# A MetaFormer block's last stage by 512 tokens, with the shared weights stationary and the gathered rows added first

## The chip, the cores and the metric

The kernel runs on one NeuronCore of one Trainium2 chip. The metric is the device time of one execution in microseconds, lower is better. The engines are PE (TensorE, matmuls), DVE (VectorE), ACT (ScalarE), POOL (GpSimd) and SP (SyncE, which here only issues DMAs).

## The reference

Input `x` has 512 channels and 64 x 64 pixels, that is N = 4096 tokens of C = 512. Two residual blocks follow each other:

```python
x = x + conv_attention(layernorm(x))        # qkv, 3x3 depthwise conv, rotary, 7x7 neighbourhood attention
t = tokens(x)
tn = layernorm(t)
# routed part: softmax router over 64 experts, top 6 of each token, at most CAP tokens an expert
# shared part, two shared experts of width 256 side by side (512 hidden units):
shared_out = (silu(tn @ Wg) * (tn @ Wu)) @ Wd / 2
t = t + shared_out + sum_over_6(gate * expert_row)
```

All is fp32. The change concerns the last two lines alone.

## The kernel before

The program has five stages one behind the other, each a block in which every engine has its own program and the engines meet at semaphores: layer norm and angle tables; qkv, convolution and rotary; attention and routing (it writes `x1_d`, the tokens after the first residual, and `tn_d`, their normed form, to HBM, 128 tokens a tile); `expert_blocks` (it writes the rows of all experts to `rows_d`, and loads the shared weights `up` [128, 4, 1024] and `down` [128, 4, 512] into SBUF); and `shared_and_combine`, which the change rewrites.

`shared_and_combine` works on NT = 32 tiles of 128 tokens, in pairs. Buffers are double, one for even and one for odd tiles. `pipeline` (L988) writes the order of PE, ACT and DVE by hand: `first`, then `step(j, s)` for every tile in a loop in registers, then `last`. For one tile:

- SP loads `tn` (L1289) and `x1` (L1291). The token load waits for the turn of the tile two before (`tn_turned`), the x1 load for the shared add of the tile two before (`shared_in`).
- PE turns the tokens with four transposes into one PSUM bank, `ps_x` (`turn_tokens`, L1317). ACT copies it to `tnT` (L1372).
- PE makes gate and up (`go_up`, L1326): `tnT` is stationary, the weights are moving, so the hidden units come out token by token. ACT takes the silu (L1378), DVE multiplies it by up (`gated`, L1441).
- As the down product contracts over hidden units, PE turns `h` with four transposes into `ps_h` (`turn_hidden`, L1335), and ACT copies it to `hT` (L1384). PE makes the down product (`go_down`, L1343).
- DVE works out which rows of `rows_d` the tile's six experts wrote (`place_rows`, L1424 to L1433, nine small operations for each tile). POOL then issues six indirect DMAs, the gathers (L1302), into `got`.
- DVE combines (`combine`): half the down product plus x1 (L1449), and then the six gathered rows, each times its gate (L1453).
- ACT stores the tile (L1388).

A step of PE is turn_hidden(s-1), go_up(s), turn_tokens(s+1), go_down(s-1). A step of DVE is gated(s), combine(s-1), place_rows(s+1):

```python
def step(j, s):
    gated(j, s)
    combine(j, s - 1)
    place_rows(j, s + 1)
```

Each matmul of 128x512 in fp32 appears as two in the trace, so the four of one product are x8 there. `wait(eng, sem, value)` waits only for a value above 0; `Chain` makes DVE wait for its own operation before. In the profile's names buffer numbers are left out, so `x1` reads `x`, and `ps_x_` and `tn` are this stage's.

Of the kernel before, what the change touches and what calls it, by code (L numbers as in the profile page):

```python
# [5 lines left out]
i32 = mybir.dt.int32  # L6
u32 = mybir.dt.uint32
ALU = mybir.AluOpType
# [17 lines left out]
E = 64  # L26
# [1232 lines left out]
def shared_and_combine(nc, up, down, tn_d, x1_d, rows_d, out, k_sb, gates, experts_of, slots_of, starts):  # L1259

    tn_v, x1_v, out_v = (a.rearrange("(t p) c -> t p c", p=P) for a in (tn_d, x1_d, out))
    one_tile = lambda a, t: a[bass.ds(t, 1), :, :].rearrange("a p n -> (a p) n")
    PAIRS = NT // 2
    with ExitStack() as ctx:
# [3 lines left out]
        tn = [sb(f"tn_{s}", [P, C]) for s in range(2)]  # L1268
        x1 = [sb(f"x1_{s}", [P, C]) for s in range(2)]
        got = [[sb(f"got{s}{c}", [P, C]) for c in range(TOPK)] for s in range(2)]  # L1270
        place = [sb(f"place{s}", [P, TOPK], i32) for s in range(2)]
        gate = [sb(f"gate{s}", [P, TOPK]) for s in range(2)]
        chosen, slot, row, spare_row = sb("chosen_", [P, TOPK, E]), sb("slot_", [P, TOPK]), sb("row_", [P, TOPK]), sb("spare_row", [P, 1])
        tnT, sg, h, hT, o = [[sb(f"{n}{s}", [P, C]) for s in range(2)] for n in ("tnT_", "sg_", "h_", "hT_", "o")]
        ps_x, ps_h = ps("ps_x_"), ps("ps_h_")
        ps_g, ps_u, ps_y = [[ps(f"{n}{s}") for s in range(2)] for n in ("ps_g_", "ps_u_", "ps_y_")]
        tn_in, x1_in, rows_in, stored = [[sem(f"{n}{s}") for s in range(2)] for n in ("tn_in", "x1_in", "rows_in", "stored")]
        setup, placed, tn_turned, tn_copied, up_done, silu_done, h_done, h_turned, h_copied, down_done, shared_in, dve_steps, done = [
            sem(n) for n in ("setup", "placed", "tn_turned", "tn_copied", "up_done", "silu_done", "h_done", "h_turned", "h_copied",
                             "down_done", "shared_in", "dve_steps", "done")]  # L1280
        passed = sem("passed")

        with nc.Block() as block:  # L1283
            @block.sync
            def _(sp):
                def turn(j):
                    for s in range(2):
                        wait(sp, tn_turned, 2 * j + s - 1)
                        sp.dma_start(tn[s][:, :], one_tile(tn_v, 2 * j + s)).then_inc(tn_in[s], 16)  # L1289
                        wait(sp, shared_in, 2 * j + s - 1)  # L1290
                        sp.dma_start(x1[s][:, :], one_tile(x1_v, 2 * j + s)).then_inc(x1_in[s], 16)  # L1291

                turns(sp, PAIRS, turn)

            @block.gpsimd
            def _(pool):
                def turn(j):
                    for s in range(2):
                        pool.wait_ge(placed, 2 * j + s + 1)
                        settled(pool, passed)  # L1300
                        for c in range(TOPK):
                            nc.gpsimd.indirect_dma_start(out=got[s][c][:, :], out_offset=None, in_=rows_d,  # L1302
                                                         in_offset=bass.IndirectOffsetOnAxis(place[s][:, c:c + 1], 0)).then_inc(rows_in[s], 16)

                turns(pool, PAIRS, turn)

            @block.tensor
            def _(pe):
                ident = k_sb[:, K_ID:K_ID + P]

                def turn_tokens(j, i):
                    t = 2 * j + i
                    pe.wait_ge(tn_in[i % 2], 16 * (j + i // 2 + 1))
                    wait(pe, tn_copied, t)
                    for c in range(CC):
                        at = slice(c * P, (c + 1) * P)
                        last = nc.tensor.transpose(ps_x[:, at], tn[i % 2][:, at], ident)  # L1317
                    last.then_inc(tn_turned, 1)

                def go_up(j, s):  # L1320
                    t = 2 * j + s
                    pe.wait_ge(tn_copied, t + 1)
                    wait(pe, h_done, t - 1)
                    for bank, at in ((ps_g[s], 0), (ps_u[s], SH)):
                        for c in range(CC):
                            last = nc.tensor.matmul(bank[:, :], tnT[s][:, c * P:(c + 1) * P], up[:, c, at:at + SH], start=c == 0, stop=c == CC - 1)  # L1326
                        last.then_inc(up_done, 1)

                def turn_hidden(j, i):
                    t = 2 * j + i  # L1330
                    pe.wait_ge(h_done, t + 1)
                    wait(pe, h_copied, t)
                    for c in range(SC):
                        at = slice(c * P, (c + 1) * P)
                        last = nc.tensor.transpose(ps_h[:, at], h[i % 2][:, at], ident)  # L1335
                    last.then_inc(h_turned, 1)

                def go_down(j, i):
                    t = 2 * j + i
                    pe.wait_ge(h_copied, t + 1)  # L1340
                    wait(pe, shared_in, t - 1)
                    for c in range(SC):
                        last = nc.tensor.matmul(ps_y[i % 2][:, :], hT[i % 2][:, c * P:(c + 1) * P], down[:, c, :], start=c == 0, stop=c == SC - 1)  # L1343
                    last.then_inc(down_done, 1)

                def first():
                    turn_tokens(0, 0)
                    go_up(0, 0)
                    turn_tokens(0, 1)

                def step(j, s):
                    turn_hidden(j, s - 1)
                    go_up(j, s)
                    turn_tokens(j, s + 1)
                    go_down(j, s - 1)

                def last(j):
                    turn_hidden(j, 0)
                    go_up(j, 1)
                    go_down(j, 0)  # L1360
                    turn_hidden(j, 1)
                    go_down(j, 1)

                pipeline(pe, 2, PAIRS, first, step, last)

            @block.scalar
            def _(act):
                def copy_tokens(j, i):
                    t = 2 * j + i
                    act.wait_ge(tn_turned, t + 1)  # L1370
                    wait(act, up_done, 2 * t - 2)
                    nc.scalar.activation(tnT[i % 2][:, :], ps_x[:, :], ACT.Copy).then_inc(tn_copied, 1)  # L1372

                def silu(j, s):
                    t = 2 * j + s
                    act.wait_ge(up_done, 2 * t + 1)
                    wait(act, h_done, t - 1)
                    nc.scalar.activation(sg[s][:, :], ps_g[s][:, :], ACT.Silu).then_inc(silu_done, 1)  # L1378

                def copy_hidden(j, i):  # L1380
                    t = 2 * j + i
                    act.wait_ge(h_turned, t + 1)
                    wait(act, down_done, t - 1)
                    nc.scalar.activation(hT[i % 2][:, :], ps_h[:, :], ACT.Copy).then_inc(h_copied, 1)  # L1384

                def store(j, i):
                    act.wait_ge(done, 2 * j + i + 1)
                    act.dma_start(one_tile(out_v, 2 * j + i), o[i % 2][:, :]).then_inc(stored[i % 2], 16)  # L1388

                def first():  # L1390
                    copy_tokens(0, 0)
                    silu(0, 0)
                    copy_tokens(0, 1)

                def step(j, s):
                    copy_hidden(j, s - 1)
                    silu(j, s)
                    copy_tokens(j, s + 1)
                    if not (isinstance(j, int) and j == 0):
                        store(j, s - 2)  # L1400

                def last(j):
                    copy_hidden(j, 0)
                    silu(j, 1)
                    store(j, -1)
                    copy_hidden(j, 1)
                    store(j, 0)
                    store(j, 1)

                pipeline(act, 2, PAIRS, first, step, last)  # L1410
                for s in range(2):
                    act.wait_ge(stored[s], 16 * PAIRS)

            @block.vector
            def _(dve):
                link = Chain(dve, dve_steps)
                nc.vector.tensor_scalar(spare_row[:, :], k_sb[:, K_P:K_P + 1], float((NB - 1) * P), None, ALU.add).then_inc(setup, 1)
                dve.wait_ge(setup, 1)

                def place_rows(j, i):  # L1420
# [163 lines left out]
```

## Time and profile before

| | |
|---|---|
| median of 3 runs | 3179.8 us (3172.03 to 3186.11) |
| the profiled execution, its time | 3186.92 us |
| its span, first to last instruction | 3185.3 us |
| mean granted clock of TensorE | 0.908 |
| busy over the span: PE, DVE, ACT, POOL | 2693.6, 1654.3, 862.4, 1209.8 us |
| mean DMA rate | 135 GB/s |

The shares over the span are a mean over five stages. The stage that is changed fills the last 380 us, from the first token load at 2805.70 us on, and is read by itself. Times in the rows are us from the span's start.

### The profile page before, as it was taken

The numbers are of one execution on the slowest core, as the hardware profiler recorded it, in microseconds if no ns is written. First come the engines' busy times: TensorE is split into PE (matmuls) and PEld (weight loads), VectorE is DVE, ScalarE is ACT, GpSimd is POOL, SyncE is SP. The second block draws the span as 40 slices with busy tenths as digits, with TensorE's granted clock in tenths as the row PEclk, the third lists the DMA queues.
The fourth block names the chain that finished last, engine by engine and source line by source line (L and its number), as shares of the span: only waits on it lengthen the run. The fifth ranks groups of instructions, "written<-read, shape, count | busy, mean of one in ns | idle before, by whom it ended". The sixth has DMA issues, their size and how long they took to land. (4 is left out here: it accounts for less than half of the span.)

```text
span 3185.3 us, 39949 instructions
## 1 busy us (share of the span) xinstructions
PE 2693.6 (85%) x9851; PEld 1388.0 (44%) x9852; DVE 1654.3 (52%) x2663; ACT 862.4 (27%) x1895; POOL 1209.8 (38%) x1007
## 2 busy tenths in 40 slices
PE   6574664665488999985799999999999999989998
PEld 2232332233255666553344444444444444444443
DVE  7499999999147666767111111111111111147777
ACT  2331222222354444440122222222222222211111
POOL 5444665530014444447322222222222222135565
PEclk8897787787699888986899999999999999999999
DMA  3303022122633333311665444366445454556665
GB/s 123 99 20 66 33 56 72 43 66 76 184 115 109 109 109 109 109 60 40 227 209 198 145 152 152 131 205 211 149 148 190 155 185 160 192 179 211 210 215 187
DMA packets 173736, 430.67 MB, mean 135 GB/s; under 512 B 31955, under 2 KB 55763, under 8 KB 163156
## 3 DMA queue, kind: packets, MB, share of 16 engines
q1 hardware_dynamic: 92244, 257.40, 25.1%
q0 software_dynamic: 45696, 107.22, 11.8%
q10 hardware_dynamic: 35712, 65.03, 5.3%
q8 instruction: 42, 0.69, 0.1%
q14 instruction: 42, 0.34, 0.0%
HBM read 304.34 MB, written 125.21 MB: 135 GB/s over the span
## 5 line engine op out<-in xcount | busy, mean ns | idle before, releaser
L1146 PE MATMUL ps_u<-w,xT 128*128 x1728 | 782.2, 595 | 1.5 <-DVE xT L1237 1.5
L452 DVE SCALAR_TENSOR_TENSOR acc<-raw,tp,acc 128x4096 f32<-128x4096 f32 x96 | 632.6, 6599 | 37.2 <-ACT acc L407 34.2
L1241 DVE TENSOR_TENSOR h<-sg,ps_u 128x256 f32<-128x256 f32 x216 | 90.9, 421 | 1046.4 <-ACT sg L1203 1046.4
L1098 POOL DMA_INDIRECT xg<-tn_d,ids x216 | 215.4, 997 | 825.1 <-PE ps_x L1130 588.3
L1146 PEld LDWEIGHTS ps_u<-w,xT 128*128 128x128 f32 x1728 | 313.1, 191 | 315.2 <-issue 315.1
L1164 PE MATMUL ps_y<-w,hT 128*128 x864 | 406.6, 593 | 1.5 <-ACT hT L1198 1.5
L354 PE MATMUL ps_q<-xn,wt 128*128 128x512 f32 x768 | 333.6, 595 | 28.5 <-DMA tp<-in_taps 28.5
L1302 POOL DMA_INDIRECT got<-rows_d,place x192 | 210.4, 1096 | 201.8 <-DVE place L1433 142.9
L354 PEld LDWEIGHTS ps_q<-xn,wt 128*128 128x128 f32 x768 | 146.5, 191 | 212.9 <-issue 183.5
L1210 ACT ACTIVATE y<-ps_y 128x512 f32<-128x512 f32 x216 | 129.0, 597 | 387.7 <-PE ps_y L1164 387.7
L362 PE MATMUL ps_r<-acc,k_sb 128*128 128x512 f32 x128 | 77.1, 769 | 180.4 <-DVE acc L452 180.4
L938 POOL DMA_INDIRECT ids_d<-token,row_to x192 | 191.2, 996 | 54.8 <-issue 54.2
L1203 ACT ACTIVATE sg<-ps_u 128x256 f32<-128x256 f32 x216 | 82.7, 383 | 445.8 <-PE ps_u L1146 445.8
L1164 PEld LDWEIGHTS ps_y<-w,hT 128*128 128x128 f32 x864 | 147.4, 191 | 105.4 <-issue 105.4
L792 DVE CUSTOM_DVE_ANT_0 score<-ps_s,mask 128x308 f32<-128x308 f32 x256 | 112.4, 475 | 142.0 <-PE ps_s L639 115.7
L482 POOL TENSOR_TENSOR rot<-acc,cs 128x4096 f32<-128x4096 f32 x8 | 94.6, 11821 | 231.0 <-DVE acc L452 154.4
L1130 PEld LDWEIGHTS ps_x<-k_sb,xg 128*128 128x128 f32 x864 | 108.1, 141 | 142.6 <-issue 113.5
L751 ACT ACTIVATE probT<-ps_t 110x768 f32<-110x768 f32 x128 | 103.1, 806 | 205.3 <-PE ps_t L648 205.3
L1091 POOL DMA_DIRECT2D ids<-ids_d x216 | 118.8, 550 | 95.6 <-issue 57.4
L1237 DVE COPY xT<-ps_x 128x512 f32<-128x512 f32 x216 | 147.5, 683 | 14.4 <-PE ps_x L1130 14.4
L1130 PE MATMUL ps_x<-k_sb,xg 128*128 128x128 f32 x864 | 130.2, 273 | 28.2 <-DMA xg<-tn_d,ids 28.2
L1453 DVE SCALAR_TENSOR_TENSOR o<-got,gate,o 128x512 f32<-128x512 f32 x192 | 144.8, 754 | 13.7 <-DMA got<-rows_d,place 4.1
(185 smaller groups left out, 3483.9 us busy)
## 6 DMA issues: line engine op xcount, KB each, us to landing
w<-in_experts SPq DMA_DIRECT2D x64, 1536.0 KB, 8.3
rows_d<-y ACTq DMA_DIRECT2D x216, 256.0 KB, 3.1
qk_d<-rot SPq DMA_DIRECT2D x8, 2048.0 KB, 6.6
k<-qk_d SPq DMA_DIRECT2D x8, 1792.0 KB, 12.9
v<-v_win SPq DMA_DIRECT2D x64, 220.0 KB
rows_d<-zero SPq DMA_DIRECT2D x10, 1024.0 KB, 4.5
xc<-in_x SPq DMA_DIRECT2D x8, 1024.0 KB, 5.3
q<-qk_d SPq DMA_DIRECT2D x8, 1024.0 KB, 8.9
```

The lines of the kernel that those rows point to most:

```text
L354: last = nc.tensor.matmul(ps_q[n % 4][:, :], wt[s][:, c, :], xn[:, c, n * CH:(n + 1) * CH], start=c == 0, stop=c == CC - 1)
L452: nc.vector.scalar_tensor_tensor(acc[s][:, :, :], raw[s][:, dy:dy + IMG, dx:dx + IMG], tp[s][:, t:t + 1], acc[s][:, :, :], ALU.mult, ALU.a ...
L938: nc.gpsimd.indirect_dma_start(out=ids_d, out_offset=bass.IndirectOffsetOnAxis(row_to[r % 2][:, c:c + 1], 0), in_=token[r % 2][:, :], in_o ...
L1091: pool.dma_start(ids[s][:, :], ids_d[bass.ds(row, P), :]).then_inc(ids_in[s], 16)
L1098: nc.gpsimd.indirect_dma_start(out=xg[s][:, :], out_offset=None, in_=tn_d, in_offset=bass.IndirectOffsetOnAxis(ids[s][:, :], 0)).then_inc( ...
L1130: last = nc.tensor.transpose(ps_x[i % 2][:, at], xg[s][:, at], ident)
L1146: last = nc.tensor.matmul(ps_u[s % 2][:, :], xT[s % 2][:, c * P:(c + 1) * P], w[:, bass.ds(slot, 1), c * 2 * F:(c + 1) * 2 * F].rearrange( ...
L1164: last = nc.tensor.matmul(ps_y[i % 2][:, :], hT[i % 2][:, c * P:(c + 1) * P], w[:, bass.ds(slot, 1), UP + c * C:UP + (c + 1) * C].rearrang ...
L1210: nc.scalar.activation(y[i % R][:, :], ps_y[i % 2][:, :], ACT.Copy).then_inc(y_copied, 1)
L1237: nc.vector.tensor_copy(xT[i % 2][:, :], ps_x[i % 2][:, :]).then_inc(x_copied, 1)
L1302: nc.gpsimd.indirect_dma_start(out=got[s][c][:, :], out_offset=None, in_=rows_d, in_offset=bass.IndirectOffsetOnAxis(place[s][:, c:c + 1], ...
L1453: add = nc.vector.scalar_tensor_tensor(o[s][:, :], got[s][c][:, :], gate[s][:, c:c + 1], o[s][:, :], ALU.mult, ALU.add)
```

## The change

`shared_and_combine` is written anew, without loops in registers.

- Tokens go in eight groups of 512 (four tiles). Four turned tiles fill `tnT` [128, 4, 512]; gate and up for 128 hidden units (index f, four of them) take the weights as the stationary operand and the 512 tokens as the moving one. So the hidden units come out channel-major, as the down product wants them: `turn_hidden`, `ps_h`, `h` and ACT's copy of it are gone. The number of matmuls and their sizes stay.
- The order of PE: step n = 4g + f makes gate and up of (g, f), turns tile n + 4 for the next group, and makes the down product of tile n - 4.
- Placement is done for four tiles at once, on 128 x 1536, in the DVE step with f = 1, for the group after.
- DVE adds the six gathered rows onto x1 first (`add_rows`, for tile n - 2), and then half the down product (`add_shared`, for tile n - 4). `tn`, `x1`, `o` and `got` have four buffers each. Gathers wait for the adds of the tile four before.
- Stores are issued by SP, not ACT, in one written order with both loads.

```diff
             @block.sync
             def _(sp):
-                def turn(j):
-                    for s in range(2):
-                        wait(sp, tn_turned, 2 * j + s - 1)
-                        sp.dma_start(tn[s][:, :], one_tile(tn_v, 2 * j + s)).then_inc(tn_in[s], 16)
-                        wait(sp, shared_in, 2 * j + s - 1)
-                        sp.dma_start(x1[s][:, :], one_tile(x1_v, 2 * j + s)).then_inc(x1_in[s], 16)
-
-                turns(sp, PAIRS, turn)
+                def load_normed(t):
+                    wait(sp, tn_turned, t - 3)
+                    sp.dma_start(tn[t % 4][:, :], tn_v[t, :, :]).then_inc(tn_in[t % 4], 16)
+
+                def load_x1(t):
+                    wait(sp, gathered, t - 3)
+                    sp.dma_start(x1[t % 4][:, :], x1_v[t, :, :]).then_inc(x1_in[t % 4], 16)
+
+                for t in range(4):
+                    load_normed(t)
+                for t in range(4):
+                    load_x1(t)
+                for t in range(4, 8):
+                    load_normed(t)
+                for t in range(NT):
+                    if t + 4 < NT:
+                        load_x1(t + 4)
+                    if t + 8 < NT:
+                        load_normed(t + 8)
+                    sp.wait_ge(done, t + 1)
+                    sp.dma_start(out_v[t, :, :], o[t % 4][:, :]).then_inc(stored[t % 4], 16)
...
             @block.tensor
...
+                def go_up(g, f):
+                    n = SC * g + f
+                    if f == 0:
+                        pe.wait_ge(tn_copied, TILES * (g + 1))
+                    wait(pe, silu_done, n - 1)
+                    for c in range(CC):
+                        last = nc.tensor.matmul(ps_g[n % 2][:, :], up[:, c, f * P:(f + 1) * P], tnT[g % 2][:, c, :], start=c == 0, stop=c == CC - 1)
+                    last.then_inc(gate_done, 1)
...
+                def go_down(t):
+                    g, i = divmod(t, TILES)
+                    pe.wait_ge(h_done, SC * (g + 1))
+                    wait(pe, done, t - 1)
+                    for f in range(SC):
+                        last = nc.tensor.matmul(ps_y[t % 2][:, :], hT[g % 2][:, f, i * P:(i + 1) * P], down[:, f, :], start=f == 0, stop=f == SC - 1)
                     last.then_inc(down_done, 1)
...
+                for t in range(TILES):
+                    turn_tokens(t)
+                for g in range(GROUPS + 1):
+                    for f in range(SC):
+                        if g < GROUPS:
+                            go_up(g, f)
+                        if g + 1 < GROUPS:
+                            turn_tokens(TILES * (g + 1) + f)
+                        if g > 0:
+                            go_down(TILES * (g - 1) + f)
...
             @block.vector
...
+                for n in range(SC * (GROUPS + 1)):
+                    g, f = divmod(n, SC)
+                    if g < GROUPS:
+                        hidden(n)
+                    if f == 1 and g + 1 < GROUPS:
+                        place_rows(g + 1)
+                    if 0 <= n - AHEAD < NT:
+                        add_rows(n - AHEAD)
+                    if g > 0:
+                        add_shared(n - SC)
```

How the change moves instructions, at the places that the prediction speaks of. First SP, in the loop of the stage before (two tiles); the stores are not among its rows, they are ACT's:

```order
L1289 DMA tn_0<-tn_d 128x512
L1291 DMA x1_0<-x1_d 128x512
L1289 ISA
L1289 DMA tn_1<-tn_d 128x512
L1291 DMA x1_1<-x1_d 128x512
```

And SP now, from the store of tile 0 to that of tile 3. The loads of `tn_1`, `tn_2` and `tn_3` are those of tiles 9, 10 and 11:

```order
L1307 DMA out_tok<-o_0 128x512
L1293 DMA x1_1<-x1_d 128x512
L1289 DMA tn_1<-tn_d 128x512
L1307 DMA out_tok<-o_1 128x512
L1293 DMA x1_2<-x1_d 128x512
L1289 DMA tn_2<-tn_d 128x512
L1307 DMA out_tok<-o_2 128x512
L1293 DMA x1_3<-x1_d 128x512
L1289 DMA tn_3<-tn_d 128x512
L1307 DMA out_tok<-o_3 128x512
```

The store of tile t-1 now stands ahead of the token load of tile t+8 in the same queue.

DVE now, in a step with f = 1 in the middle of the stage (`x_3` is the x1 buffer; the six adds are the two rows of L1418, the shared add is L1427):

```order
L1410 TENSOR_TENSOR hT<-sg,ps_u__1 128x512
L1395 TENSOR_TENSOR chosen_<-k_sb,experts_of 128x1536
L1397 TENSOR_TENSOR chosen_<-chosen_,starts 128x1536
L1398 TENSOR_REDUCE row_<-chosen_ 128x24
L1399 TENSOR_SCALAR fits_<-slots_of 128x24
L1400 TENSOR_TENSOR row_<-row_,slots_of 128x24
L1401 SCALAR_TENSOR_TENSOR row_<-row_,spare_row,fits_ 128x24
L1402 TENSOR_SCALAR place<-row_,spare_row 128x24
L1418 SCALAR_TENSOR_TENSOR o<-got,gates,x_3 128x512
L1418 SCALAR_TENSOR_TENSOR o<-got,gates,o 128x512 x5
L1427 SCALAR_TENSOR_TENSOR o<-ps_y__1,o 128x512
```

The placement of four tiles stands between the product of the hidden units and the adds; in the other three steps of a group its seven rows are missing.

PE now, in two steps of the middle of the stage:

```order
L1340 MATMUL ps_g__0<-tnT_1,up 128x512 x4
L1344 MATMUL ps_u__0<-tnT_1,up 128x512 x4
L1331 MATMUL ps_x__0<-k_sb,tn_0 128x128 x4
L1352 MATMUL ps_y__0<-down,hT_0 128x512 x4
L1340 MATMUL ps_g__1<-tnT_1,up 128x512 x4
L1344 MATMUL ps_u__1<-tnT_1,up 128x512 x4
L1331 MATMUL ps_x__1<-k_sb,tn_1 128x128 x4
L1352 MATMUL ps_y__1<-down,hT_0 128x512 x4
```

Against the five pieces of a tile before, the turn of hidden units is gone; the token turn stands between the up product and the down product.

## Rows read from the trace of the kernel before

**Rows 1.** Busy time by window: us, then busy and count of each engine, clock, DMA
```profile
2820.00:3155.00 335.00, 334.41 (x962) 159.74 (x960) 254.16 (x504) 54.33 (x91) 191.57 (x174) 1.00 0.65 204
```

**Rows 2.** Waits of PE from 2820 to 3164: total, times, longest
```profile
PE ps_h_ L1335 <- DVE h L1441: 0.4, 1, 0.4
```

**Rows 3.** Chain of waits, one tile of the steady part: start, us, what
```profile
2962.92 0.44 PE ps_x_ L1317 x4
2963.36 3.44 PE ps_y L1343 x8
2966.79 0.44 PE ps_h_ L1335 x4
2967.23 3.44 PE ps_g L1326 x8
2970.66 3.43 PE ps_u L1326 x8
```

**Rows 4.** Chain of waits, start of the stage
```profile
2805.70 2.60 DMA tn<-tn_d
...
2810.14 6.43 PE ps_g L1326 x8
```

**Rows 5.** Timeline of the stage's end: start, us, engine, line, idle before
```profile
3160.53 3.60 PE L1326 MATMUL ps_u<-up,tnT 128*128 128x512 f32 x8
...
3173.35 0.95 POOL L1302 DMA_INDIRECT got<-rows_d,place  x1 [0.30 <-issue]
3177.86 4.69 DVE L1453 SCALAR_TENSOR_TENSOR o<-got,gate,o 128x512 f32<-128x512 f32 x6 [4.12 <-DMA got<-rows_d,place]
```

**Rows 6.** The page's costliest groups: the products of the second stage, weights stationary
```profile
L354 PE MATMUL ps_q<-xn,wt 128*128 128x512 f32 x768 | 333.6, 595 | 28.5 <-DMA tp<-in_taps 28.5
```

**Rows 7.** Groups by form, 2780 to 3186: busy us, mean ns of one, idle before
```profile
L1302 POOL DMA_INDIRECT got<-rows_d,place x192 | 210.4, 1096 | 201.8 <-DVE place L1433 142.9 <-issue 58.9
L1453 DVE SCALAR_TENSOR_TENSOR o<-got,gate,o 128x512 f32<-128x512 f32 x192 | 144.8, 754 | 13.7 <-DMA got<-rows_d,place 4.1
L1326 PE MATMUL ps_g<-up,tnT 128*128 128x512 f32 x256 | 118.0, 605 | 0.7 <-ACT tnT L1372 0.7
...
L1449 DVE SCALAR_TENSOR_TENSOR o<-ps_y,x 128x512 f32<-128x512 f32 x32 | 22.1, 692 | 42.7 <-PE ps_y L1343 42.6
L1441 DVE TENSOR_TENSOR h<-sg,ps_u 128x512 f32<-128x512 f32 x32 | 22.0, 687 | 29.3 <-PE ps_u L1326 16.1 <-DVE place L1433 13.1
...
L1426 DVE TENSOR_TENSOR chosen_<-k_sb,experts_of 128x384 f32<-128x384 f32 x32 | 17.9, 560 | 3.6
...
L1433 DVE TENSOR_SCALAR place<-row_,spare_row 128x6 int32<-128x6 f32 x32 | 7.4, 231 | 1.1
...
L1430 DVE TENSOR_TENSOR row_<-row_,slot_ 128x6 f32<-128x6 f32 x32 | 5.3, 165 | 1.1
```

**Rows 8.** Timeline of SP's queue, one load of x1 (the tokens' is alike)
```profile
2956.56 0.33 SPq L1291 DMA_DIRECT2D x<-x_d  x1
```

**Rows 9.** DMA issues of the stage: count, KB each, median us to landing
```profile
tn<-tn_d SPq DMA_DIRECT2D x32, 256.0 KB, 4.5
x<-x_d SPq DMA_DIRECT2D x32, 256.0 KB, 3.6
out_tok<-o ACTq DMA_DIRECT2D x32, 256.0 KB, 2.2
```

**Rows 10.** Timeline of PE behind an idle of the stage before
```profile
2772.57 0.69 PE L1156 MATMUL ps_h<-k_sb,h 128*128 128x128 f32 x2 [7.28 <-issue]
2773.05 6.20 PE L1146 MATMUL ps_u<-w,xT 128*128 x8
```

**Rows 11.** Busy time by window at that idle and at the stage's start, as rows 1
```profile
2767.90:2772.60 4.70, 0.03 (x1) 0.03 (x1) 0.00 (x0) 0.00 (x0) 0.00 (x0) 0.50 0.63 235
2772.60:2778.10 5.50, 5.50 (x8) 2.42 (x9) 0.00 (x0) 0.38 (x1) 0.00 (x0) 0.50 0.51 191
...
2808.30:2815.60 7.30, 6.57 (x11) 3.07 (x12) 0.52 (x3) 0.60 (x1) 4.67 (x5) 0.50 0.74 231
```

More of the change, by code:

```diff
@@ L1267, in shared_and_combine @@
         ps = lambda n: ctx.enter_context(nc.psum_tensor(n, [P, CH], fp32))
[L1268 to L1280, printed above, removed]
@@ L1281, in shared_and_combine @@
-        passed = sem("passed")
+        tn, x1, o = [[sb(f"{n}_{s}", [P, C]) for s in range(4)] for n in ("tn", "x1", "o")]
+        got = [[sb(f"got{s}{c}", [P, C]) for c in range(TOPK)] for s in range(4)]
+        place = [sb(f"place{s}", [P, TILES * TOPK], i32) for s in range(2)]
+        chosen = sb("chosen_", [P, TILES * TOPK, E])
+        row, fits = sb("row_", [P, TILES * TOPK]), sb("fits_", [P, TILES * TOPK])
+        spare_row = sb("spare_row", [P, 1])
+        tnT = [sb(f"tnT_{s}", [P, CC, CH]) for s in range(2)]
@@ new lines, in shared_and_combine @@
+        sg = [sb(f"sg_{s}", [P, CH]) for s in range(2)]
+        hT = [sb(f"hT_{s}", [P, SC, CH]) for s in range(2)]
+        ps_x, ps_g, ps_u, ps_y = [[ps(f"{n}_{s}") for s in range(2)] for n in ("ps_x_", "ps_g_", "ps_u_", "ps_y_")]
+        tn_in, x1_in, rows_in, stored = [[sem(f"{n}{s}") for s in range(4)] for n in ("tn_in", "x1_in", "rows_in", "stored")]
+        tn_turned, tn_copied, gate_done, up_done, silu_done, h_done, down_done, gathered, done = [
+            sem(n) for n in ("tn_turned", "tn_copied", "gate_done", "up_done", "silu_done", "h_done", "down_done", "gathered", "done")]
@@ L1283, in shared_and_combine @@
+        placed, steps = sem("placed"), sem("dve_steps")
         with nc.Block() as block:
@@ L1295, in _ @@
+                for s in range(4):
+                    sp.wait_ge(stored[s], 16 * (NT // 4))
             @block.gpsimd
             def _(pool):
[L1297 to L1303, printed above, removed]
@@ L1305, in _ @@
-                turns(pool, PAIRS, turn)
+                for t in range(NT):
+                    g, i = divmod(t, TILES)
+                    pool.wait_ge(placed, g + 1)
+                    wait(pool, gathered, t - 3)
+                    for c in range(TOPK):
+                        at = i * TOPK + c
+                        nc.gpsimd.indirect_dma_start(out=got[t % 4][c][:, :], out_offset=None, in_=rows_d,
+                                                     in_offset=bass.IndirectOffsetOnAxis(place[g % 2][:, at:at + 1], 0)).then_inc(rows_in[t % 4], 16)
@@ L1318, in turn_tokens @@
                     last.then_inc(tn_turned, 1)
[L1320 to L1343, printed above, removed]
-                    last.then_inc(down_done, 1)
@@ L1346, in first @@
[L1346 to L1362, printed above, removed]
@@ L1364, in _ @@
-                pipeline(pe, 2, PAIRS, first, step, last)
+                def go_up(g, f):
[6 more added lines that the diff above has]
+                    last.then_inc(gate_done, 1)
+                    wait(pe, h_done, n - 1)
+                    for c in range(CC):
+                        last = nc.tensor.matmul(ps_u[n % 2][:, :], up[:, c, SH + f * P:SH + (f + 1) * P], tnT[g % 2][:, c, :], start=c == 0, stop=c == CC - 1)
+                    last.then_inc(up_done, 1)
@@ L1366, in _, with copy_tokens @@
             @block.scalar
             def _(act):
-                def copy_tokens(j, i):
-                    t = 2 * j + i
+                def copy_tokens(t):
+                    g, i = divmod(t, TILES)
                     act.wait_ge(tn_turned, t + 1)
[L1371 to L1410, printed above, removed]
@@ L1411, in _ @@
-                for s in range(2):
-                    act.wait_ge(stored[s], 16 * PAIRS)
+                    wait(act, up_done, SC * (g - 1))
+                    nc.scalar.activation(tnT[g % 2][:, :, i * P:(i + 1) * P], ps_x[t % 2][:, :].rearrange("p (c t) -> p c t", t=P), ACT.Copy).then_inc(tn_copied, 1)
+                for t in range(TILES):
+                    copy_tokens(t)
+                for g in range(GROUPS):
+                    for f in range(SC):
+                        n = SC * g + f
+                        act.wait_ge(gate_done, n + 1)
+                        wait(act, h_done, n - 1)
+                        nc.scalar.activation(sg[n % 2][:, :], ps_g[n % 2][:, :], ACT.Silu).then_inc(silu_done, 1)
+                        if g + 1 < GROUPS:
+                            copy_tokens(TILES * (g + 1) + f)
@@ L1436, in gated @@
[L1436 to L1451 removed]
+                link = Chain(dve, steps)
@@ new lines, in place_rows @@
+                def place_rows(g):
+                    at = slice(g * TILES * TOPK, (g + 1) * TILES * TOPK)
+                    if g >= 2:
+                        for t in range(TILES * (g - 2), TILES * (g - 1)):
+                            dve.wait_ge(rows_in[t % 4], 16 * TOPK * (t // 4 + 1))
+                    link(nc.vector.tensor_tensor(chosen[:, :, :], k_sb[:, K_IOTA:K_IOTA + E].unsqueeze(1).to_broadcast([P, TILES * TOPK, E]),
+                                                 experts_of[:, at].unsqueeze(2).to_broadcast([P, TILES * TOPK, E]), ALU.is_equal))
+                    link(nc.vector.tensor_tensor(chosen[:, :, :], chosen[:, :, :], starts[:, :].unsqueeze(1).to_broadcast([P, TILES * TOPK, E]), ALU.mult))
+                    link(nc.vector.tensor_reduce(row[:, :], chosen[:, :, :], AX.X, ALU.add))
+                    link(nc.vector.tensor_scalar(fits[:, :], slots_of[:, at], float(CAP), None, ALU.is_lt))
+                    link(nc.vector.tensor_tensor(row[:, :], row[:, :], slots_of[:, at], ALU.add))
+                    link(nc.vector.scalar_tensor_tensor(row[:, :], row[:, :], spare_row[:, :], fits[:, :], ALU.subtract, ALU.mult))
+                    nc.vector.tensor_scalar(place[g % 2][:, :], row[:, :], spare_row[:, :], None, ALU.add).then_inc(placed, 1)
+                    dve.wait_ge(placed, g + 1)
@@ new lines, in hidden, with add_rows @@
+                def hidden(n):
+                    g, f = divmod(n, SC)
+                    dve.wait_ge(silu_done, n + 1)
+                    dve.wait_ge(up_done, n + 1)
+                    wait(dve, down_done, TILES * (g - 1))
+                    nc.vector.tensor_tensor(hT[g % 2][:, f, :], sg[n % 2][:, :], ps_u[n % 2][:, :], ALU.mult).then_inc(h_done, 1)
+                def add_rows(t):
+                    dve.wait_ge(x1_in[t % 4], 16 * (t // 4 + 1))
+                    dve.wait_ge(rows_in[t % 4], 16 * TOPK * (t // 4 + 1))
+                    wait(dve, stored[t % 4], 16 * (t // 4))
+                    so_far = x1[t % 4]
@@ L1452, in combine @@
                     for c in range(TOPK):
-                        add = nc.vector.scalar_tensor_tensor(o[s][:, :], got[s][c][:, :], gate[s][:, c:c + 1], o[s][:, :], ALU.mult, ALU.add)
+                        add = nc.vector.scalar_tensor_tensor(o[t % 4][:, :], got[t % 4][c][:, :], gates[:, t * TOPK + c:t * TOPK + c + 1], so_far[:, :], ALU.mult, ALU.add)
+                        so_far = o[t % 4]
                         if c < TOPK - 1:
                             link(add)
-                    add.then_inc(done, 1)
@@ L1457, in combine @@
-                    dve.wait_ge(done, t + 1)
-                def first():
-                    place_rows(0, 0)
-                    gated(0, 0)
-                    place_rows(0, 1)
-                def step(j, s):
-                    gated(j, s)
-                    combine(j, s - 1)
-                    place_rows(j, s + 1)
-                def last(j):
-                    gated(j, 1)
-                    combine(j, 0)
-                    combine(j, 1)
-                pipeline(dve, 2, PAIRS, first, step, last, link, 2 * (TOPK - 1 + 7))
+                    add.then_inc(gathered, 1)
```

51 lines of the change are left out of this document (14 added, 37 removed).

## The prediction

> **What bounds the kernel now.** I read the stages by window first. From 2820 to 3155 us, nearly all of the last stage, PE is busy for 334.41 of 335.00 us at the full clock, DVE for 254 and POOL for 192 [rows 1]. The waits of PE in that stretch hold a single one, of 0.4 us [rows 2]: nothing but PE's own work sets the pace. The chain of waits shows the period of one tile as five pieces, turn of tokens 0.44, down 3.44, turn of hidden 0.44, gate 3.44, up 3.43: 11.18 us, with no gap [rows 3]. The stage starts when the first tokens land, 2.60 us after their issue; the first gate product runs at the low clock, 6.43 us instead of 3.60 [rows 4]. It ends behind DVE and POOL: the last up product closes at 3164.1, the last gather of the last tile starts only at 3173.35, the six adds at 3177.86, and the span closes at 3185.3 [rows 5], 21.2 us after that up product.
>
> **What is removed.** Products keep their number and size: 8 gate or up matmuls and 4 down matmuls of 512 columns for each tile's worth of work, at the 3.43 us of a group of four in rows 3. That the weights are now stationary and the tokens moving should change no duration: the first convolution's products (L354) run that way round, at a mean of 595 ns, and the gate products the other way, at 605 with the slow first ones among them [rows 6, 7]. The turn of hidden goes: 32 x 0.44 = 14.1 us on the bound engine. A step of PE becomes 10.74 us. The ACT copies behind it were off the path and are costed at nothing.
>
> **What moves, at the two ends.** The first gate product now needs four tiles turned instead of one. The first lands as before; the other three at about 1.3 us each (256 KB at the stage's some 200 GB/s, [rows 1]), then turn and copy: the fourth is ready 4.0 us later than the first was, at 2814.1. From there to the end of the last up product PE has 64 products of 3.43, 28 turns of 0.44 and 27 down products: 324.4 us, plus 0.8 where step 4 waits for a copy that no down product hides, plus 2 for the low clock at the start (2.8 before). That is 3141.3. Behind it, on DVE: hidden 0.8, adds of tile 29 4.7, shared add of 27 0.7, adds of 30, shared 28, adds of 31, shared 29: done at +17.2. The last down product waits for that one (it needs its PSUM buffer), closes at +20.8, then 0.7, and 2.7 for the store (as now from the end of the adds to that of the span [rows 5]): +24.2. The gathers are no longer in that tail, but the adds queue up in it. Without anything else the span would be 3165.5, 20 us less than now.
>
> **What is added: a wait of the token load.** This decides. PE turns tile t+8 in step t+4 of its new order, right behind that step's up product. SP's program puts the load of tile t+8 behind the store of tile t-1, because one queue now carries both in program order. The store waits for the shared add of tile t-1, the last thing DVE does in step t+3. The buffer itself has been free since step t, but the load can't be issued. So from the end of an up product to the tokens of the next step runs a chain: DVE hears of it 0.1, hidden 0.7, (placement), six adds 4.72 and 0.1 of gaps, shared add 0.7 [rows 7], SP starts 0.05 later and issues the store and x1 first, 0.33 each and a gap [rows 8], some 0.8, then the load's landing. PE wants it 10.74 after the up product, less 0.17 since it starts a piece ahead of the close of the one before: 10.6.
>
> The landing: now the token load takes a median of 4.5 us, x1 3.6 and the store 2.2 (on ACT's queue) [rows 9]; a load alone took 2.60 [rows 4]. Tokens are issued some 0.8 behind x1, and so land 1.7 later than x1 does. With one more transfer ahead in the same queue I bound it by 4.5 (it costs nothing) and 6.2 (as much again as x1 costs the tokens), and take 5.3, the middle, as a 2.2 us store is the lighter neighbour. The Trainium skill (DMA: Bandwidth & Descriptors, Issuing engines are not separate DMA queues) says that DMAs of all issuers share the same 16 engines and that the issuer only matters for issue time; by that the landing would stay at 4.5, and the sum would be 10 us less. No row here has a store in the loads' queue.
>
> The placement, now once for four tiles, in DVE's step with f = 1: its three wide operations take 0.56 at 384 elements, the smallest 0.17 at 6 [rows 7], so 1.03 ns per element, and 1536 elements are 1.75 us (a line that also gives 0.69 for 512, as L1449 has). Three of these, the small four at 0.8 (0.17 to 0.23 each) and gaps: 6.3 us; the upper bound, four times the row, gives 7.8. In all it is less DVE work than four small placements, but in one piece.
>
> So a plain step's chain is 0.1 + 0.7 + 4.8 + 0.7 + 0.05 + 0.8 + 5.3 = 12.4, which is 1.8 late, and one with the placement 18.7, 8.1 late. A stall falls behind the up product of its own step, so it gives the next chain that much more room. Per group of four steps: 8.1 - 0.2 behind the placement, 0.2 (the shared add now waits for its down product), 1.8 - 0.2, 0.2: 9.9 us. PE turns its last tokens in step 27, so there are six such groups, the first with 8.3 as tile 8 was loaded early: 8.3 + 5 x 9.9 = 57.8 us.
>
> **The clock behind each long stall.** The trace has one idle of PE in a busy stretch of nearly that length: 7.28 us before 2772.57. The granted clock is 0.50 (1.2 GHz) from 2767.9 on and for 5.5 us after work resumes, and eight matmuls take 6.20 us instead of 3.60 [rows 10, 11]. A stall of 7.9 us should do the same: half of 5.5, 2.8 us, six times, 16.8. It adds in full, since every piece from the stall to the next placement is on PE. Bounds: 0, and 3.7 as behind the stage's start, where the clock stayed low for 7.3 us [rows 11].
>
> **Other work.** POOL's six gathers take 1.10 each [rows 7] and 0.3 between them, 8.4 us a tile, under 10.74, and are now issued up to four tiles ahead, when the adds free their buffers: no wait. x1 is issued behind the same stores but is read three steps later. Stores moved from ACT to SP have nobody behind them but the loads counted above.
>
> **The sum.** 3165.5 + 57.8 + 16.8 = 3240.1 of span, against 3185.3: 54.8 more. The profiled execution took 3186.92, 1.6 above its span and 7.1 above the median of the runs, 3179.8. On the median: 3234.6.
>
> **Rivals.**
> - *Late, but lightly* (0.20): the same wait, with tokens at 4.5 and the clock kept. 3240.1 - 0.8 x 12 - 16.8 = 3213.7, so 3208. For it: a queue shared is no slower than two. Against it: the idle in rows 10.
> - *Late, and heavier* (0.12): landing 6.2 (+0.9 x 12), placement 7.8 (+1.5 x 6), clock low as at the start (+0.9 x 6): some 25 more, 3260. The gathers of a tile start just as the adds end, so they always fall on these loads.
> - *No change* (0.06): tokens land in 2.6 as the lone one did, and the clock holds. Then plain steps are on time and only placements stall, 5.4 x 6 = 32, which eats the 20 us and 12 more: 3192.
> - *The removed turns decide* (0.05), faster: the loads are in time. Then the span is 3165.5, and the time 3160. It decides once the chain is within 10.6 us, that is, with landings under 3.5 in a plain step and, in the placement step, with a placement of nearly nothing: only if DVE's wide operations ran several times faster than the line through rows 7. PE being the one busy engine [rows 1] speaks for it, the order of SP's program against.
>
> **How the numbers follow.** The forecast keeps 0.57. About 0.5% is what a measurement of this kernel can tell from no change, 16 us. Faster has the last rival, 0.05; within has the third and nothing else, 0.06; slower the rest, 0.89. The range runs from the light case with a little less landing, 3200, to the heavy one, 3260.
>
> **What would show it.** In the profile after: token turns (L1331) with an idle of PE before them that the waits give to the token load (or SP), six of 7 to 9 us and as many of 1 to 2; the placements on DVE at 1.7 to 1.8 us for each wide operation; PE pieces doubled behind each long idle and a clock at 0.5 there; PE's whole busy work 14 us less at the full clock; the last gather over long before the last down product. Wrong would be: no idle before L1331, tokens landing several us ahead of their turn, or a PE that waits for another thing, hidden or the gathers.

## The result and the profile after

The changed kernel takes 3233.53 us (median of 4 runs, 3213.06 to 3245.47) against 3182.95 for the kernel before in the same comparison (4 runs): 1.0149 times as long, 95% interval 1.0079 to 1.0218. It is slower, by 1.5%. The profiled execution is the longest of the four, 3245.47, with a span of 3243.8 us.

The two spans hold more than the change. The stage starts with its first token load, at 2805.7 us before [rows 4] and at 2817.1 now, though the program ahead of it is the same; in the profiles of this study that moment lies anywhere from 2804.4 to 2817.4. So what follows is read by the stage time, from that load to the end of the span: 379.6 us before, 426.7 now, 47.1 more.

From the first gate product to the end of the last up product, one window each (us; busy and count of PE, PEld, DVE, ACT, POOL; granted clock, DMA share, GB/s). The kernel before:

```profile
2810.10:3164.10 354.00, 353.37 (x1001) 168.32 (x1002) 261.67 (x516) 56.12 (x94) 203.37 (x186) 0.99 0.65 203
```

The changed kernel:

```profile
2824.30:3220.40 396.10, 343.80 (x841) 155.16 (x842) 209.19 (x281) 35.82 (x60) 198.97 (x192) 0.94 0.58 182
```

PE's work in this window shrank by 160 records and by 9.6 us of busy time (128 records are the removed turns; the other 32, turns and down products, now lie before or behind the window), and PE is idle for 52.3 us where it was idle for 0.6. DVE has 52 us less to do in this window and the DMA rate fell: nothing became a throughput bound. The waits of PE (total, times, longest), where rows 2 had one of 0.4:

```profile
PE ps_x__0 L1331 <- DMA tn<-tn_d: 46.8, 10, 7.4
PE ps_x__1 L1331 <- DMA tn<-tn_d: 10.7, 9, 2.2
PE ps_y L1164 <- ACT hT L1198: 1.6, 1, 1.6
PE ps_y__1 L1352 <- DVE o L1427: 1.5, 1, 1.5
PE ps_g__0 L1340 <- ACT tnT L1372: 1.4, 2, 0.7
PE ps_y__0 L1352 <- DVE o L1427: 1.0, 1, 1.0
```

57.5 us wait for tokens, 5.9 of them at the stage's start, as before. A wait "for a DMA" says little until one sees what the DMA waited for. The chain of waits shows it, through the step with the placement and the step behind it (start, us, what):

```profile
2982.42 2.99 DMA got<-rows_d,place
2985.41 1.75 DVE chosen_ L1395
...
2987.18 1.77 DVE chosen_ L1397
...
2988.97 1.76 DVE row_ L1398
...
2991.47 0.25 DVE place L1402
...
2991.74 0.76 DVE o L1418
...
2996.35 0.70 DVE o L1427
...
2997.06 0.34 SPq L1307
...
2997.44 0.43 SPq L1293
...
2998.23 4.53 DMA tn<-tn_d
...
3002.80 1.11 PE ps_x__0 L1331 x4
3003.91 5.43 PE ps_y__0 L1352 x8
...
3009.37 0.70 DVE o L1427
...
3010.09 0.34 SPq L1307
...
3010.48 0.43 SPq L1293
...
3010.95 5.84 DMA tn<-tn_d
...
3016.83 0.66 PE ps_x__1 L1331 x4
```

The first line names the gather that landed last, but DVE did not wait for it. Its timeline has the product of hidden units, itself released by the up product, ending just where the placement starts:

```profile
2984.79 0.69 DVE L1410 TENSOR_TENSOR hT<-sg,ps_u__1 128x512 f32<-128x512 f32 x1 [6.23 <-PE ps_u__1 L1344]
```

From there the chain passes through placement, adds, shared add (L1427), the store (L1307), the x1 load (L1293), and only then the token load, which takes 4.53 us to land. PE had been idle since 2995.4. Behind the idle the first pieces take 1.11 and 5.43 instead of 0.44 and 3.44 [rows 3]. The windows of the idle and of what follows:

```profile
2995.40:3002.80 7.40, 0.04 (x1) 0.00 (x1) 6.62 (x10) 0.00 (x0) 4.68 (x4) 0.64 0.62 188
3002.80:3007.80 5.00, 5.00 (x9) 2.59 (x10) 0.00 (x0) 0.60 (x1) 3.78 (x5) 0.50 0.68 201
```

The clock is granted at half (1.2 GHz) for 5.0 us after work resumes, as for 5.5 us behind the idle of 7.28 us in rows 10 and 11.

Stage times carry a scatter of their own. In every profile of this study the clock is low when the stage starts, and for how long differs though the program ahead is the same: PE was busy at half clock there for 3.1 to 9.4 us, worth 1.5 to 4.7 us of stage. The table at the end of the experiments gives this part by itself.

### The profile page after: what moved, and what is told of

Same layout as the page of the kernel before. It is cut to its first block and busy times, and to the rows that moved or that the text cites. A ratio compares the mean times of both kernels' runs of the same rounds, so it can differ in the third digit from the quotient of the medians.

```text
span 3243.8 us, 38335 instructions
## 1 busy us (share of the span) xinstructions
PE 2707.2 (83%) x9723; PEld 1389.5 (43%) x9724; DVE 1610.5 (50%) x2431; ACT 843.4 (26%) x1863; POOL 1198.0 (37%) x1007
## 3 DMA queue, kind: packets, MB, share of 16 engines
q1 hardware_dynamic: 96852, 265.79, 25.6%
## 5 line engine op out<-in xcount | busy, mean ns | idle before, releaser
L1319 POOL DMA_INDIRECT got<-rows_d,place x192 | 199.4, 1038 | 240.6 <-DVE o L1418 138.2
L938 POOL DMA_INDIRECT ids_d<-token,row_to x192 | 190.6, 993 | 54.8 <-issue 54.2
L745 ACT ACTIVATE prob<-score,low 128x308 f32<-128x308 f32 x256 | 137.6, 542 | 0.0
```

The source lines that it names most:

```text
L745: nc.scalar.activation(prob[m % 8][:, 0:KEYS], score[m % 4][:, :], ACT.Exp, bias=low[:, m % 8:m % 8 + 1], scale=-1.0, accum_out=total[T % ...
L938: nc.gpsimd.indirect_dma_start(out=ids_d, out_offset=bass.IndirectOffsetOnAxis(row_to[r % 2][:, c:c + 1], 0), in_=token[r % 2][:, :], in_o ...
L1319: nc.gpsimd.indirect_dma_start(out=got[t % 4][c][:, :], out_offset=None, in_=rows_d, in_offset=bass.IndirectOffsetOnAxis(place[g % 2][:, a ...
```

## The experiments

Three theories for the 47 us. **A**: SP's order puts the store of tile t-1 ahead of the token load of tile t+8, so tokens wait for the end of a DVE step. **B**: DVE's step with four placements, 12.5 us, is longer than PE's of 10.7 and holds PE itself. **C**: three transfers in one queue land too late, whatever stands ahead of them in the order.

**One place earlier.** The least edit against A:

```diff
-                for t in range(4, 8):
+                for t in range(4, 9):
                     load_normed(t)
...
-                    if t + 8 < NT:
-                        load_normed(t + 8)
+                    if t + 9 < NT:
+                        load_normed(t + 9)
```

> The token load of tile t+9 (not t+8) stands behind the store of tile t-1 on SP; nothing else changes. Stage time is from the first token load to the end of the span: 379.6 us before, 426.7 with the change. Theory A (the store of tile t-1 stands ahead of the tokens that PE wants one step later): the load has 10.7 us more, so even the placement step's chain of some 18 us is in time; the 51.6 us of stalls, the 14.6 of low clock and 4 of restarts go, stage 355 to 361, time some 0.7% under the kernel before. Theory B (DVE's step with the placement of four tiles is longer than PE's and holds PE itself): waits of PE of about 6 us a group remain, now for hidden or the shared add, stage 410 or more. Theory C (three transfers in one queue land too late): landings stay at 4 to 7 us and there is still some stall.

Measured: stage 356.9 us, time 0.9938 of the kernel before, 95% interval 0.9917 to 0.9959. Its window and its waits of PE:

```profile
2822.40:3148.40 326.00, 325.28 (x841) 149.56 (x842) 208.12 (x281) 35.82 (x60) 210.01 (x192) 1.00 0.69 222
```

```profile
PE ps_x__0 L1331 <- DMA tn<-tn_d: 6.5, 2, 5.9
```

The place in the issue order is worth 69.8 us. B is out, as the placement is where it was. C is out as the cause, as the queue carries the same three transfers; their landings even have a longer median here, with 222 GB/s instead of 182 on the way, but now nobody waits for them. The token loads with the change, and here:

```profile
tn<-tn_d SPq DMA_DIRECT2D x32, 256.0 KB, 4.3
tn<-tn_d SPq DMA_DIRECT2D x32, 256.0 KB, 4.6
```

Against the changed kernel the window is 70.1 shorter: 51.6 of idle and 18.5 of PE's busy time.

**Placement last.** The order inside DVE's step:

```diff
-                    if f == 1 and g + 1 < GROUPS:
-                        place_rows(g + 1)
                     if 0 <= n - AHEAD < NT:
                         add_rows(n - AHEAD)
                     if g > 0:
                         add_shared(n - SC)
+                    if f == 1 and g + 1 < GROUPS:
+                        place_rows(g + 1)
```

> The placement of four tiles moves behind the shared add within its DVE step; SP's order stays. Theory A: done of that step is no longer 6.3 us late; the long stalls (6.2 to 7.4 us) shrink to about 2 to 4, as the next hidden product starts 1 to 2 us late, and the clock mostly holds; stage 380 to 395. Theory B (the length of the DVE step counts, not its order): the long stalls stay at 6 us or more, stage 420 or more.

Measured: stage 372.2, below the range expected, though the start alone cost it 3.1 us more of low clock than the one-place shift. The same DVE work in a step of the same length, and the long stalls are gone; what is left, but for two short ones of `ps_x__0`, is twelve of at most 1.5 us:

```profile
PE ps_x__1 L1331 <- DMA tn<-tn_d: 9.0, 12, 1.5
```

The expected 2 to 4 us each did not come. The forecast's landing was 5.3 us; here the token loads behind a store landed in 2.9 to 5.0 us, most of them in 4.0 to 4.5.

**Tokens by ACT.** SP keeps x1 and the stores:

```diff
                     nc.scalar.activation(tnT[g % 2][:, :, i * P:(i + 1) * P], ..., ACT.Copy).then_inc(tn_copied, 1)
+                    if t + 4 < NT:
+                        act.dma_start(tn[t % 4][:, :], tn_v[t + 4, :, :]).then_inc(tn_in[t % 4], 16)
```

> ACT issues the token load of tile t+4 right behind its copy of tile t, on its own queue; SP keeps x1 and the stores. Theory A: no stall on tokens, stage 355 to 361, as with the load one place earlier. Theory C: here alone the stalls go, as the tokens have a queue to themselves. If both this and the one-place shift reach the same stage time within 2 us, the shared queue has no cost of its own.

Measured: stage 360.0, time 0.9928 (0.9899 to 0.9956). 3.1 us more of stage than the one-place shift, outside the 2 us I had set. But from PE's first turn on the clock was low for 10.7 us here, all at the stage's start, against 3.6 there, and PE was busy for 9.2 and 3.1 of them: 6.1 us at half speed are 3.1 of work. That accounts for the difference, and a queue of their own brings the tokens no measurable gain.

**Placement tile by tile.** `place_rows(n + TILES)` in every DVE step, on 128x384, with eight `place` buffers:

```diff
-                    if f == 1 and g + 1 < GROUPS:
-                        place_rows(g + 1)
+                    if g + 1 < GROUPS:
+                        place_rows(n + TILES)
```

> Placement for one tile in each DVE step (128x384, some 2.4 us) in place of four tiles in one step of four; SP's order stays. Theory A: every step's chain is 2.4 us longer than a plain one, some 14 against 10.6, and a stall gives room to the next: stalls of 3 to 4.5 us in every other step, 7 to 9 us a group; fewer falls of the clock; stage 400 to 420. Theory B: no DVE step is longer than PE's any more, so the stalls vanish, stage 355 to 365.

Measured: stage 410.3, in A's range. No DVE step is longer than PE's any more, and there are still 37.1 us of stalls. One is of 5.9 us, behind the first load that stands behind a store (tile 9), which took 6.2 us to land; then every other step has one of 2.6 to 3.3, a little below the 3 to 4.5 expected:

```profile
PE ps_x__1 L1329 <- DMA tn<-tn_d: 37.1, 12, 5.9
```

That is what A says of a chain 2.4 us longer in every step, and B says the opposite.

**Down product before the turn.** PE's step is go_up, go_down, turn_tokens.

> PE makes the down product of its step before it turns the tokens, so the turn comes 3.4 us later; SP's order and the placement stay. Theory A: each token load has 3.4 us more. The plain steps are in time, the long stalls (6.2 to 7.4 us) shrink to 3 to 4, six of them; the clock falls less or not. To pay: up to 0.8 us at each group's start for the copy of the last turn, 6. Stage 380 to 395. If the stalls stay at 6 us or more, the load does not wait for what theory A says.

Measured: stage 399.1, above the range. The stalls did shrink, to 3.1 to 4.1 us, and the copies cost 5.5 us in eight waits. The miss is the clock. PE was busy at half clock for 9.3 us at the start, where the changed kernel had 3.7, which is 2.8 us of stage and chance; and the clock fell at each of the six stalls but the first, for 24.1 us, which is 12 (timeline of PE, start, us, idle before):

```profile
2989.86 1.12 PE L1331 MATMUL ps_x__0<-k_sb,tn 128*128 128x128 f32 x4 [4.12 <-DMA tn<-tn_d]
2990.76 6.09 PE L1340 MATMUL ps_g__1<-tnT,up 128*128 128x512 f32 x8
```

About half the stall, and no less of low clock behind it: 4.8 us a fall, where the six long stalls of the changed kernel had 4.3.

**Placement twice.** A suspected cost doubled: a loop of two around the placement but for its last operation, from the second group on.

> DVE does the placement of four tiles (all but its last operation) twice in each group from the second on, 6.1 us more in six steps that matter; all else as with the change. Theory A: DVE's placement is on the chain to the tokens, so each long stall grows by all of it, from 6.4 to about 12.5 us: 37 more, and 0 to 6 more of low clock, stage 463 to 470. If DVE's work were hidden beside PE, the stage would stay within some us of 426.7.

Measured: stage 466.0, 39.3 more, of which 2.8 are the longer low clock at its start. The long stalls are 8.7 and then 12.1 to 12.9:

```profile
PE ps_x__0 L1331 <- DMA tn<-tn_d: 79.0, 9, 12.9
```

The last five long stalls grew by 5.5 to 6.3 us, for 6.1 more of placement: DVE's time goes onto the chain one for one. The low clock behind them did not last longer in proportion: behind the stalls PE was busy at half clock for 33.1 us, against 29.2 with the change, which is 2 us more of work.

**The turns put back.** On the one-place shift, four transposes of `hT` into the bank of the down product, ahead of each:

> The one-place shift, and four transposes of hidden units put back ahead of every down product on PE (into the bank that the product then overwrites), with no copy behind them. It prices the removed turns alone: if they are worth 0.44 us a tile on a PE that is never idle, the stage is 14.1 longer than 356.9, some 370 to 372; if PE had room beside something else, it stays near 357.

Measured: stage 369.0, 12.1 more, a little below the range. The 14.1 us of PE are there (360.6 us of busy time in the stage, against 346.5); as the last down products come later, PE waits 1.0 us for a shared add at the end instead of 2.5, and 0.4 us less at the start. The removed turns are worth what rows 3 say.

**The tail.** With the stall gone the end is what is left to gain: the adds of the last tiles stand ahead of shared adds that PE waits for. First AHEAD = 1 (the adds of a tile one step earlier), with the token load three places earlier:

> Token load of tile t+11 behind the store of tile t-1 (three places earlier), and the gathered rows are added one step earlier (AHEAD = 1), so that one set of six adds fewer stands in the tail. Against the one-place shift alone (stage 356.9): the two waits of PE for the shared add at the end (1.0 and 1.5 us) go, and the tail is some 3 us shorter: stage 352 to 355, time about 0.8% under the kernel before.

Measured: stage 359.0, time 0.9931 (0.9903 to 0.996). The 352 to 355 expected was missed. The tail from the end of the last up product is 25.6 us, not shorter than 23.4. The timeline of DVE and PE shows why (start, us, idle before):

```profile
3156.07 0.75 DVE L1418 SCALAR_TENSOR_TENSOR o<-got,gates,x 128x512 f32<-128x512 f32 x1 [2.17 <-DMA out_tok<-o]
...
3161.51 5.37 PE L1352 MATMUL ps_y__0<-down,hT 128*128 128x512 f32 x8 [3.28 <-DVE o L1427]
```

The adds of tile 31 came early enough to wait for the store of tile 27, which frees their `o` buffer; PE then waited 3.28 us and worked on at half clock. A control with the load three places earlier and nothing else:

> Token load of tile t+11 behind the store of tile t-1, nothing else: the AHEAD = 1 kernel without its AHEAD = 1. If one place was enough, the stage is that of the one-place shift, 356.9, within 2 us, and the tail from the end of the last up product to the end of the span is 23.4 as there, where the AHEAD = 1 kernel has 25.6. Then the 2.2 us more in that tail are AHEAD = 1's own (the adds of the last tile wait for a store to free their o buffer).

Measured: stage 356.6, tail 23.45. One place was enough, and the loss above belongs to AHEAD = 1. Last, the AHEAD = 1 kernel with eight `o` buffers and the shared adds first in the last four steps (the edit of the order alone is shown):

```diff
+                    if g == GROUPS:
+                        add_shared(n - SC)
                     if 0 <= n - AHEAD < NT:
                         add_rows(n - AHEAD)
-                    if g > 0:
+                    if 0 < g < GROUPS:
                         add_shared(n - SC)
```

> As the AHEAD = 1 kernel, with eight o buffers in place of four, and in the last four DVE steps the shared add ahead of the gathered adds. The adds of the last tile no longer wait for a store, and PE's last down products no longer wait for a shared add: both waits (1.0 and 1.5, or 3.3) gone, the tail from the end of the last up product 20.5 to 21.5 us (five down products of 3.43, a shared add, a store) against 23.4, the stage 353 to 356, time some 0.7 to 0.8% under the kernel before.

Measured: stage 354.0, as expected, tail 20.4, time 0.9887 (0.9848 to 0.9927), a gain of 1.1% where 0.7 to 0.8 were expected. PE goes through its last down products without a gap, here the last three:

```profile
3153.05 3.60 PE L1354 MATMUL ps_y__1<-down,hT 128*128 128x512 f32 x8
3156.48 3.60 PE L1354 MATMUL ps_y__0<-down,hT 128*128 128x512 f32 x8
3159.91 3.60 PE L1354 MATMUL ps_y__1<-down,hT 128*128 128x512 f32 x8
```

It beats the kernel before, and in its stage the one-place shift by 2.9 us. What the buffers and the order are worth one by one was not measured. The stage times beside each other:

| kernel | stage, us | tail, us | low clock with PE busy, us | of it at the start |
|---|---|---|---|---|
| before | 379.6 | 21.1 | 6.6 | 6.6 |
| the change | 426.7 | 23.5 | 33.0 | 3.7 |
| tokens one place earlier | 356.9 | 23.4 | 3.1 | 3.1 |
| tokens three places earlier | 356.6 | 23.5 | 3.8 | 3.8 |
| tokens by ACT | 360.0 | 23.5 | 9.2 | 9.2 |
| placement last | 372.2 | 23.5 | 9.4 | 9.4 |
| placement by tile | 410.3 | 23.5 | 26.6 | 3.1 |
| down before turn | 399.1 | 23.5 | 33.4 | 9.3 |
| placement twice | 466.0 | 23.4 | 42.5 | 9.4 |
| one place earlier, turns back | 369.0 | 23.8 | 3.8 | 3.8 |
| AHEAD = 1 | 359.0 | 25.6 | 6.5 | 3.1 |
| eight o, shared adds first | 354.0 | 20.4 | 3.4 | 3.4 |

(Low clock with PE busy is the overlap of PE's busy stretches with the clock's low grants, from the stage's start to its end. Each stage time is that of one profiled execution.)

## Why the prediction was right, and which terms were off

The forecast was 3234.6 us, in a range of 3200 to 3260; the median is 3233.53. The mechanism is the one named. That the two agree within about 1 us is luck: the four runs span 32 us, the median also carries the scatter of the stages ahead, and errors of the terms cancel in part. On the stage alone the forecast was 54.8 us more and 47.1 were measured. Term by term:

- **Removed turns, 14.1**: right. The experiment that puts them back shows 14.1 of PE's busy time and 12.1 in the stage.
- **Without the stall, 20 us less than before**: the one-place shift is 22.7 less. The start was cheaper than I had it. With the change the four tiles landed 0.6 to 1.2 us apart and not 1.3, the first gate product started 7.2 us after the first load instead of 8.4 (7.5 with the shift), and the clock was at full from it on (3.70 us in its row, where rows 4 have 6.43). That last part is chance, as the start's low clock differs between executions.
- **Tail, +24.2**: 23.5.
- **Stalls, 57.8**: 51.6 in the window. The six long ones, of 6.0 to 7.4 us and not 7.9, make 38.6 where the sum had 47.6, and the shorter ones, of up to 2.2, make 13.0 where it had 10.2. The term that was mis-sized is the landing of 5.3 us, as one value for all. Behind the placement step, the six loads that end the long stalls took 3.9 to 4.5 us with a store and an x1 load ahead of them, no more than behind x1 alone [rows 9]. The load after each long stall took 5.8 to 7.5. Two or three gathers were on the way when it was issued, and one when a deciding load was; that the gathers slowed it is likely, but no run shows it by itself. The mean over the 23 loads that stood behind a store was 5.1, so the one value hid two errors that partly cancel. For the deciding load the rule of the Trainium skill (DMA: Bandwidth & Descriptors, Issuing engines are not separate DMA queues), that the choice of the issuer only saves time of issuing, was the better guide: the forecast had put the landing by that rule at 4.5 us, and the six took 4.1 on the mean with the store in SP's queue.
- **Placement, 1.75 us an operation**: right, from the line through two sizes, as is the whole of 6.3 (2985.41 to 2991.74).

```profile
L1397 DVE TENSOR_TENSOR chosen_<-chosen_,starts 128x1536 f32<-128x1536 f32 x8 | 14.1, 1758 | 0.3
L1398 DVE TENSOR_REDUCE row_<-chosen_ 128x24 f32<-128x1536 f32 x8 | 14.0, 1754 | 0.3
```

- **Six adds, 4.8**: 4.7 (2991.74 to 2996.43). Rows 7 give 6 x 0.754 = 4.5 without gaps, so the 4.72 already held the gaps that the forecast added once more.
- **Clock, 16.8**: about 15. PE was busy at half clock for 33.0 us of the stage, against 3.1 with the stall gone; half the difference is 15.0. Behind the six long stalls PE was busy at low clock for 2.9 to 5.6 us each, 25.8 together, which is 12.9 of work; the clock also fell once behind a stall of 2.0, for 3.4.
- **Not in the sum**: each of the 18 stalls in the window also costs a restart. At the full clock a turn behind a wait takes 0.66 us and not 0.44, which makes about 4 us, the rest of the 18.5 of busy time.

Of the rivals, the faster one (3160) is what the kernel does once the load is in time: 3166.88 for the one-place shift, in a comparison where the kernel before had 3187.38. Its condition was put rightly: a chain within one step. The light rival's landing, 4.5, was the nearer one for the deciding loads, but it needed the clock to hold, and the clock fell; the heavy one needed a placement of 7.8 us, and it took 6.3.

## What to carry to other kernels

A queue that issues in one written order makes every load behind a store wait for what the store waits for. When stores move into a queue of loads, write down for each load which work it now stands behind and when its reader comes; here they were less than one step apart, and one place earlier in the order turned 1.5% slower into 0.6% faster. Merging small operations into one large one saves their fixed costs, but it lengthens the one step it lands in, so it matters what that step's last result releases. And prefer many tiny waits of PE to few long ones, as its clock reacts: with the placement last, its waits on tokens of up to 1.5 us had no low clock behind them. Better still is none at all.

## What the runs showed of the hardware that I had not expected

Stalls of PE of about 3 us often came with a fall of the clock to half. With the down product before the turn, five of six stalls of 3.1 to 4.1 us did, and with the placement by tile the one of 5.9 us and six of the eleven of 2.6 to 3.3 us, in turn with five that did not. Halving a stall of 6 us therefore did not halve its price: behind its stalls that kernel had 24.1 us of busy time at half clock in five falls, the changed one 29.2 in seven. Stalls of 12 us cost little more clock than stalls of 6 (33.1 us with the placement twice). In the placement-last kernel, whose stalls on tokens are at most 1.5 us, the clock did not fall again after the start.

The straight line through DVE's times, on which the forecast had relied, held further than its two points: two wide operations and one reduction took 0.55 to 0.56 us at 384 elements and 1.75 to 1.76 at 1536, with 0.17 for the smallest at 6 and 0.69 for the product of hidden units at 512.
